# Who issues the transfers of the down projection: SyncE takes the w2 loads, GpSimd the row transfers beside its renormalisations

### Which function is being tuned?

```python
x = layernorm(x + attention(x, Wq, bq, Wk, bk, Wv, bv))      # 16 heads, 4 key/value groups, causal
def ternary_quant(w):
    s = mean(abs(w)); return clip(round(w / s), -1, 1) * s
h1 = einsum('bsd,hd->bsh', x, ternary_quant(w1))             # d = 2048, h = 5461
h3 = einsum('bsd,hd->bsh', x, ternary_quant(w3))
g = silu(h1) * h3
x = layernorm(x + einsum('bsh,dh->bsd', g, ternary_quant(w2)))
```

### What was edited?

All 87 w2 loads move, with their waits, from GpSimd's queue to SyncE's. GpSimd's queue takes the reloads, residual rows and spills, in one fixed order with the renormalisations, which no longer stand between loads. Of the kept sums, one stood behind w1's tile 16, two behind 17 and one behind 18; now all four stand behind tile 18, the last of w1 before the pairs. Arithmetic, sizes and buffers stay.

```diff
-    KEPT_AT = {16: 1, 17: 2, 18: 1}
+    KEPT_AT = {18: 4}
@@ sp_pass
-        part_of(0, *C12_)
-        residual(*C11_)
-        part_of(0, *C21_)
-        residual(*C22_)
-        for rows_h in (C11_, C12_, C22_, C21_):
-            spill(*rows_h)
-            part_of(1, *rows_h)
+        for u, (j, lo, hi) in enumerate(W2UNIT):
+            if j == 0:
+                w.wait_ge(sg, t1_no(NQ - 2))
+            elif j == 1:
+                w.wait_ge(t2, NQ)
+            elif j == 2:
+                w.wait_ge(sg if t1_on_act(NQ - 1) else t1, t1_no(NQ - 1))
+            elif j in (3, 4, 5):
+                w.wait_ge(pm, pm_no(NQ - 1, {3: M6, 4: M5, 5: M7}[j]))
+            elif w2_before(u) in CLIPPED:
+                w.wait_ge(w2c_s, CLIPPED.index(w2_before(u)) + 1)
+            else:
+                k = w2_before(u)
+                w.wait_ge(w2q_s, k + 1 - sum(i <= k for i in CLIPPED))
+            e.dma_start(out=unit_cols(W2F, u),
+                        in_=d_w2[:, W2OFF[u]:W2OFF[u] + 512 * (hi - lo)]).then_inc(w2f_s[W2SLOT[u]].up(16), 16)
@@ pool_pass (part_of and spill move here unchanged; residual now runs over a slice of RES)
+        def residual(lo, hi):
+            for t, h in RES[lo:hi]:
+                w.wait_ge(spl_s[t], 16)
+                w.wait_ge(rz, res_no(t, h) - 1)
+                e.dma_start(out=RB[:], in_=d_sp[t][:, 512 * h:512 * h + 512]).then_inc(rb_s.up(16), 16)
-        behind = {11: (0, C12_), 14: (0, C21_), 23: (1, C11_), 29: (1, C12_), 32: (1, C22_), 35: (1, C21_)}
-        renorms = {units_of(j)[-1] + 4: (cp_, *rows_h) for j, (cp_, rows_h) in behind.items()}
-        for u, (j, lo, hi) in enumerate(W2UNIT):
-            ...
-            if u in renorms:
-                renorm(*renorms[u])
+        part_of(0, *C12_)
+        part_of(0, *C21_)
+        residual(0, 1)
+        renorm(0, *C12_)
+        renorm(0, *C21_)
+        residual(1, len(RES))
+        for rows_h in (C11_, C12_):
+            spill(*rows_h)
+            part_of(1, *rows_h)
+            renorm(1, *rows_h)
+        spill(*C22_)
+        part_of(1, *C22_)
+        spill(*C21_)
+        renorm(1, *C22_)
+        part_of(1, *C21_)
+        renorm(1, *C21_)
```

More of the change, by code:

```diff
@@ L849, in pool_pass, with part_of, spill @@
             e.dma_start(out=WAB[i][:], in_=d_w2[:, 2048 * j:2048 * j + 2048]).then_inc(wab_s[i].up(16), 16)
+        def part_of(cp_, rows, h):
+            for t in range(4 * rows, 4 * rows + 4):
+                if cp_:
+                    w.wait_ge(spl2_s[PART[(rows, h)]], 64)
+                else:
+                    w.wait_ge(pm, pm_no(NQ - 1))
+                    w.wait_ge(spl_s[t], 16)
+                    wait_w2(w, 5)
+                    u = units_of(8)[-1]
+                    w.wait_ge(w2f_s[w2_load(u)[0]], w2_load(u)[1])
+                c0 = 1024 * cp_ + 512 * h
+                e.dma_start(out=X2[t][:, 512 * h:512 * h + 512],
+                            in_=d_sp[t][:, c0:c0 + 512]).then_inc(x1r_s[PART[(rows, h)]].up(16), 16)
+        def spill(rows, h):
+            for t in range(4 * rows, 4 * rows + 4):
+                w.wait_ge(bs, bs_no(0, t, h))
+                e.dma_start(out=d_x2[t][:, 512 * h:512 * h + 512],
+                            in_=X2[t][:, 512 * h:512 * h + 512]).then_inc(spl2_s[PART[(rows, h)]].up(16), 16)
+        def residual(lo, hi):
+            for t, h in RES[lo:hi]:
+                w.wait_ge(spl_s[t], 16)
+                w.wait_ge(rz, res_no(t, h) - 1)
+                e.dma_start(out=RB[:], in_=d_sp[t][:, 512 * h:512 * h + 512]).then_inc(rb_s.up(16), 16)
         def renorm(cp_, rows, h):
```

### Where does the old version spend its time?

One profiled execution on the slowest core, in us unless ns is written; L12 is line 12 of the kernel. 1 busy time (PEld: TensorE's weight loads), 2 busy tenths in 40 slices (PEclk: granted clock), 3 DMA queues, 4 the chain that ended last, 5 costly groups with the idle time before them and its releaser, 6 DMA issues.

```text
span 1233.8 us, 19181 instructions; the slowest of 8 cores (1219.6 to 1233.8 us)
## 1 busy us (share of the span) xinstructions
PE 1166.8 (95%) x6277; PEld 574.2 (47%) x6400; DVE 826.0 (67%) x1235; ACT 781.8 (63%) x812; POOL 168.6 (14%) x318
## 2 busy tenths in 40 slices
PE   5899999999997999899999999999999989999995
PEld 2344466666665444344444444444444434444442
DVE  2332366777767444377887887778787866888486
ACT  0353477777788655447877778766547757478835
POOL 0010122222222000000010001010001232224200
PEclk9999999999998999999999999999999999999998
DMA  9999999999999899987999999997556768698646
GB/s 294 345 338 300 318 291 280 280 275 279 282 302 298 243 342 346 320 270 256 317 314 343 344 333 328 325 305 249 188 181 208 215 190 238 189 293 274 217 165 265
DMA packets 61594, 343.60 MB, mean 278 GB/s; under 512 B 6896, under 2 KB 7152, under 8 KB 29104
## 3 DMA queue, kind: packets, MB, share of 16 engines
q1 hardware_dynamic: 38736, 226.92, 55.4%
q0 software_dynamic: 22752, 115.35, 31.8%
HBM read 329.66 MB, written 20.97 MB: 284 GB/s over the span
## 4 chain that ended last, share of the span: by engine, by line
PE 59%; DMA 25%; issue 5%; ACT 5%; DVE 5%; POOL 1%; SPq 1%; ACTq 0%; DVEq 0%; POOLq 0%
PE ps L1081 30%; DMA ST<-w_sb 13%; PE ps L933 8%; PE ps L1191 8%; PE ps L983 5%; PE ps L961 5%; DMA W2F<-w_sb 4%; PE ps L1045 3%; DMA ST<-xT 2%; ACT W2I L1366 2%; DMA ST<-wv_sb 1%; DMA ST<-wk_sb 1%; DMA RB<-x1spill 1%; DMA WAB<-w_sb 1%; DVE X L1951 1%
## 5 line engine op out<-in xcount | busy, mean ns | idle before, releaser
L1230 ACT ACTIVATE PT<-ps 128x768 bf16<-128x768 f32 (+3 forms) x176 | 148.8, 867 | 67.7 <-PE ps L961 65.3
L1081 PE MATMUL ps<-XT,OPW 128*128 128x512 bf16 x752 | 175.0, 379 | 1.1 <-ACT TG L1424 0.3
L1081 PE MATMUL ps<-XS,OPW 128*128 128x512 bf16 x753 | 170.0, 379 | 0.8
L1045 PE MATMUL ps<-XT,QNE 128*128 128x512 bf16 x688 | 152.8, 381 | 8.2 <-DVE QNE L1551 4.4
L1214 ACT ACTIVATE ST<-ST 128x1024 f32<-128x1024 f32 (+1 forms) x66 | 95.3, 1444 | 71.2 <-DMA ST<-w_sb 71.2
L933 PE MATMUL ps<-X,WQ 128*128 128x512 bf16 x493 | 126.1, 379 | 2.6 <-DVE QT L1535 1.3
L1366 ACT ACTIVATE W2I<-W2F,SM 128x1024 int32<-128x1024 f32 (+3 forms) x87 | 97.8, 1128 | 44.4 <-DMA W2F<-w_sb 44.3
L1081 PEld LDWEIGHTS ps<-XT,OPW 128*128 128x128 bf16 x768 | 75.1, 98 | 91.1 <-issue 0.8
L1081 PEld LDWEIGHTS ps<-XS,OPW 128*128 128x128 bf16 x768 | 75.2, 98 | 90.6
L1334 ACT ACTIVATE STI<-ST,SM 128x2048 int32<-128x2048 f32 x54 | 107.4, 1993 | 9.5 <-DMA ST<-w_sb 9.5
L1045 PEld LDWEIGHTS ps<-XT,QNE 128*128 128x128 bf16 x704 | 68.9, 98 | 90.8 <-issue 9.7
(11 more groups left out here) (158 smaller groups left out, 1691.8 us busy)
## 6 DMA issues: line engine op xcount, KB each, us to landing
ST<-w_sb SPq DMA_DIRECT2D x168, 1024.0 KB, 11.9
WAB<-w_sb POOLq DMA_DIRECT2D x43, 1024.0 KB, 12.7
W2F<-w_sb POOLq DMA_DIRECT2D x73, 512.0 KB, 5.9
ST<-xT SPq DMA_DIRECT2D x16, 1024.0 KB, 13.8
XR<-xq POOLq DMA_DIRECT2D x8, 1024.0 KB, 21.0
WQ<-wq_sb POOLq DMA_DIRECT2D x16, 512.0 KB, 11.7
x1spill<-XR POOLq DMA_DIRECT2D x8, 1024.0 KB, 10.8
X<-x1spill SPq DMA_DIRECT2D x24, 256.0 KB, 5.5
```

Source lines behind the costliest of these rows:

```text
L1045: mm = e.matmul(bank(b), qn(k)[:, ec * 128:(ec + 1) * 128], XT[:, ec * 1024 + hf * 512:ec * 1024 + (hf + 1) * 512], start=(ec == 0), stop= ...
L1081: mm = e.matmul(bank(q_bank(q, i)), OPA[q % 2][a][:, k_ * 128:(k_ + 1) * 128], x(k_), start=(first and k_ == 0), stop=(k_ == 7), skip_grou ...
L1230: e.activation(dst, src, AF.Exp).then_inc(ex.up(), 1)
```

### What were the times without the change?

| | before |
|---|---|
| median of 3 runs | 1244.72 us |
| profiled execution | 1235.41 us |
| its span, slowest core (0) | 1233.8 us |
| spans of the eight cores | 1219.6 to 1233.8 us |
| PE busy | 1166.8 us (95%) |
| DVE / ACT / POOL busy | 826.0 / 781.8 / 168.6 us |
| w2 loads (W2F, line 876) | 87 issues on POOL, 46.5 us |
| renormalisations (line 857) | 24 on POOL |
| core 0, 980 to 1000 us | PE busy 17.37 of 20.00 us, granted clock 0.91 |
| core 0, 520 to 540 us | PE busy 16.92 of 20.00 us, granted clock 0.91 |

### What did the forecast say?

TensorE was taken to bound the kernel where the change acts, so only its gaps could be won: 3 us by the kept sums plus 4 us in the down projection, 1244.7 - 7 = 1237.7 us, predicted as 1238 us, range 1231 to 1246.

### What happened to the run time?

The kernel now needs 1.2% more time.

The changed kernel took 1259.75 us (median of 6 runs, 1256.27 to 1262.62) against 1245.66 us for the kernel before beside it (median of 6). The ratio is 1.0121, with a 95% interval of 1.0098 to 1.0144: 1.2% slower. The slowest core of the profiled run is now core 6, 1254.6 us.

The account below looks back on a forecast made before the run.

Parts of the forecast that it names:

- The kept sums: Around w1's tile 17 on core 0: the 4.37 us TensorE gap goes, last sum 2 to 4 us sooner, about 3 us won.
- The gaps of the down projection that the w2 loads' place caused: Down projection, cores 0 and 5: renormalisations behind w2 issues and loads behind renormalisations come sooner; 4 us taken in all.
- the gap of 4.13 us on core 5: TensorE in core 5's down projection, behind w2 work: loads no longer behind renormalisations should shorten it by a few us.
- the third late renormalisation: Core 0's down projection at 1113.88 us: costs TensorE some 2 us; 1 us counted as won, given GpSimd's new waits.
- the strongest way to the other side: GpSimd's single chain puts the second half's third renormalisation some 8 us later, kernel about 1252 us; slower overall had 0.12.
- the sum's other gains, 6 us: The forecast 7 us, from kept sums and down projection, without the 1 us counted for the renormalisation at 1113.88 us.

Follow-up runs that it names:

- the pause: Changed kernel with the third block's spill moved ahead and SyncE holding back w2 loads until the fifth residual addition: 1239.19 us against 1235.85 us, ratio 1.0013.

### Why was the prediction wrong?

I forecast a gain of 7 us, of which 3 us by the kept sums and 4 us in the down projection; the kernel became 14 us slower, 1.2%, outside the range. The loss comes from two chains of waits in GpSimd's queue; each of them holds about 10 us of TensorE's down projection.

**The kept sums: right.** I said that TensorE's gap of 4.37 us before the matmuls of w1's tile 17 would go once all four late sums of w3 stand behind tile 18, and that w3's mean would hold TensorE for part of it, 3 us won. The kept sums moved alone on the old kernel made it 0.33% faster, 4.1 us (ratio 0.9967, interval 0.9953 to 0.9982). So they have no part in the loss.

**The gaps of the down projection that the w2 loads' place caused: right, and small.** I said that renormalisations that stand behind w2 issues would come sooner, and loads that stand behind renormalisations too, 4 us won. The first renormalisation came sooner, from 985.94 to 976.52 us on core 0, and the gap of 4.13 us on core 5 vanished. With both new waits taken out, the down projection on TensorE is 264.7 us, against 266.8 us for the kernel before with the same residual loads left out: about 2 us, not 4.

**The failed step: I counted 1 us of gain for the third late renormalisation (at 1113.88 us on core 0), and named its loss only as the strongest way to the other side.** Four blocks of rows are spilled, reloaded and renormalised one after the other. In GpSimd's queue the third block's spill now stands behind the second block's renormalisation, which waits for a reload, which waits for a spill. On the slowest core the three together put that spill from 1080.76 to 1111.46 us and its renormalisation from 1108.73 to 1132.72 us, and TensorE waits 8.69 us for it and some more at a granted clock of 0.87. I had said that 8 us later would give 1252 us; the sum's other gains, 6 us, left in place, that is 1244.7 - 6 + 8 = 1246.7 us, and no row stood for the rest. It was 15 us later on core 0 (1128.97) and 24 us on core 6, 4.3 us of these by the later start of the down projection there. That could be read from the old trace: the spill landed in 7.6 us, the reload in 5.5 us, the renormalisation took 3 us, and SyncE's queue held no renormalisation between them. The two landings, core 0 before the change (DMA issues: KB each, median us to landing):

```profile
X<-x1spill SPq DMA_DIRECT2D x24, 256.0 KB, 5.5
...
x2spill<-X SPq DMA_DIRECT2D x16, 256.0 KB, 7.6
```

With that one spill issued ahead of the renormalisation the kernel is 1.0051 times the kernel before instead of 1.0121, and the down projection is 10.0 us shorter.

**The step that was missing: the eight residual loads through one buffer.** The prediction put nothing on them. Each load waits for the addition before it, and TensorE waits for evacuations that stand behind the additions: 2.27, 4.26 and 2.46 us on the slowest core, with the clock at 0.83 around them. With seven of the loads left out the changed kernel fell to 0.9999 times the kernel before, and the down projection was 10.6 us shorter; left out of the old kernel they gave 2.3 us there and nothing that the time shows (0.9994, 0.9979 to 1.0009). So the chain was there before, nearly hidden, and the change made it 8.3 us dearer.

**What made it dear.** A round trip of a residual load (issue, landing, addition) went from 5.04 to 7.31 us. Two causes were tried, both on the kernel with the spill moved ahead, where it is 6.82 us. Holding w2's loads back for 10.8 to 15.7 us, where the old order held them 17.3 to 20.3 us, brought the mean trip to 5.40 us, and to 5.04 us where the DMA share had fallen to 0.24: the big loads that no longer pause slow the small ones on the path. (DMA share on the slowest core from 1000 to 1040 us: 0.68 before, 0.88 after.) Issuing the loads from SyncE instead of GpSimd brought the trips at that same DMA share of 0.24 from 5.04 to 4.12 us, 0.9 us less. GpSimd's renormalisation, which I did not want to hold the w2 loads any more, had kept the road clear for these. On the issuing engine the Trainium skill, DMA: Bandwidth & Descriptors, Specifications, gives a first-byte latency of about 1 us for a DMA issued from GpSimd and about 0.6 us from SyncE; the direction agrees, and the measured difference of a whole trip, 0.9 us, is larger than these 0.4 us.

**The main cause**, then, is two serial chains in GpSimd's queue that the change made longer: the third block's spill behind the second block's renormalisation, 10.0 us of TensorE's down projection, and the eight residual loads, 10.6 us, of which 2.3 us were there before. That stretch is 284.9 us with both, 274.9 us without the first, 274.3 us without the second, 264.7 us without either, against 269.1 us before. From these, 269.1 + 10.0 + 8.3 - 2.1 us for the gaps that went is 285.3 us, where 284.9 us were measured. Each length is of one profile. That w2's loads cost something of their own on SyncE's queue is ruled out by the changed kernel with the spill moved and seven residual loads left out: ratio 0.9935 (0.9914 to 0.9957), where the kept sums alone gave 0.9967 and the residual loads left out of the old kernel 0.9994.

What stays open: how the 0.9 us of a trip divide between GpSimd's start and the transfer itself; and whether the order with the spill moved, the second residual load sooner or the pause is in the end as fast as the old kernel with the kept sums moved, since their ratios (1.002 and 1.0013) were not timed beside it.

### What carries over to other kernels?

An in-order queue that both issues transfers and computes on what they bring turns every landing into a wait for all that stands behind it: before work is merged into one queue, write its calls down with the landing times of the old trace (here 7.6 us for a spill, 5.5 us for a reload) and see when each would be issued. Loads that nobody waits for yet, when they are set free, slow those that somebody does: look for round trips through a single buffer in the same stretch and price them at the longer landing. And test the halves of a change apart: here one line was worth 0.33% by itself, hidden under a loss of 1.5% (1.0121 / 0.9967 = 1.0155).

### What did the runs show of the hardware that was not expected?

GpSimd's renormalisations of 128x512 float32 take 0.76 us each at the median, but on core 6 eight of them took 15.00 us after the change, and the longest single one 6.76 us (3.24 us before). The lines of the timeline around them, and the first of the eight by itself:

```profile
977.00 3.23 DVE L1990 TENSOR_TENSOR W2A<-W2B,W2A 128x2048 bf16<-128x2048 bf16 x3
977.39 15.00 POOL L865 TENSOR_SCALAR X<-X,SM 128x512 f32<-128x512 f32 x8 [8.41 <-DMA X<-x1spill]
...
980.14 3.38 DVE L2028 TENSOR_TENSOR GF<-G 128x2048 bf16<-128x2048 bf16 x5
```

```profile
977.39 6.76 POOL L865 TENSOR_SCALAR X<-X,SM 128x512 f32<-128x512 f32 x1 [8.41 <-DMA X<-x1spill]
```

The first of the eight lasts until 984.15 us; VectorE's run of eight sums of two bf16 tensors goes from 977.00 to 983.52 us. The Trainium skill, SBUF — State Buffer, SBUF: two separate sides, says of the port pair that VectorE and GpSimd share that it is "an exclusive lock, not a bandwidth split", taken also by a VectorE operation with two inputs in SBUF against a GpSimd operation that reads SBUF. The page has the first comer keep the pair for one whole instruction; in the trace GpSimd's instruction lasts past the end of all eight of VectorE's. It agrees in kind, with a longer hold than one instruction. No run here took the neighbouring sums away, so it is seen and not isolated.

A round trip of 256 KB through the same buffer, at a DMA share of 0.24 in both cases, took 5.04 us issued by GpSimd and 4.12 us issued by SyncE (means of eight cores and two trips, one profile each): on a chain of eight serial steps the issuing queue counts 0.9 us a step.
